# First layer's map turned by TensorE transposes, copied and summed by ScalarE, its maxima taken from SBUF; new order tables

## The chip, the cores and the metric

The kernel runs on one core of one Trainium2 chip (trn2). The metric is the device time of one execution in microseconds; three executions of the kernel before took 2631.88, 2635.39 and 2636.12 us, so the median is 2635.39 us. Engines are named as in the profile: PE is TensorE (PEld its weight loads), DVE is VectorE, ACT is ScalarE, POOL is GpSimd, SP is SyncE.

## The reference

Eight images of 256 channels x 64 x 64 pass through four layers, each of which begins with a group norm or ends in a residual. The part that this case touches is the first:

```python
def _zpool(x):
    return jnp.concatenate([x.max(axis=1, keepdims=True), x.mean(axis=1, keepdims=True)], axis=1)

def _gate(x, w, g, b, m, v):
    z = _zpool(x)                      # max and mean over channels (or over rows, columns)
    y = conv7x7(z, w)                  # 2 planes in, 1 out
    y = (y - m) * g / sqrt(v + EPS) + b
    return x * sigmoid(y)
```

Three such gates are made of the normed image: one pools over the channels (a map of 64 x 64 pixels), two over its columns and its rows. They are mixed with weights that come from small 1-d convolutions and a softmax. The second layer is a 3x3 convolution of 256 to 256 channels with circulant weights, the third scales each channel by a factor out of a wavelet mean and two small matrices, the fourth is window attention (windows of 8 x 8 tokens, 8 heads) with projections q, k, v and out.

## The kernel before

**Layout.** Channels lie on partitions, two halves (`t`) of 128, and one image X stays in SBUF. For each image one stream on each engine, `front`, walks the steps of the list FRONT: `norm0a` to `norm0c` (statistics of the first norm), `reduce0` to `reduce15`, `zpool`, `hwconv`, `hwgate`, `hwrows`, `band0` to `band3`, `bandcopy`, `bandturn`, `hwmean0` to `7`, `logits`, `mix`, `mixturn`, `gate0` to `17`, `norm1a` to `c`, `lift0` to `3`, `conv0.0` to `conv23.1`, `convend`. The attention of the image before, eight rows of windows, is woven between these steps in small pieces, the fills.

**What sets the order.** Every engine runs its instructions strictly in the order in which they are written. The tables FIRST (image 0), TURN (images 1 to 7), AHEAD and LAST_ROWS say which fill letters each engine plays behind each step. On PE Q is one block of a projection (6 matmuls of 512 columns for q, k or out, 12 of 256 for v), S scores, T turning of probabilities (four 128x128 transposes), W weighing of v. On ACT Q takes a projection block out of PSUM, X are eight exponentials, T takes out turned probabilities, K are tokens and residual, O heads. On DVE S adds bias and takes row maxima, T sums the exponentials and inverts the sums (total), A adds the attention's output, K makes the low halves of tokens, U takes one block of X's row maxima (L1742) or column maxima (L1749), which the gates over rows and columns need. POOL sums rows and columns (R), and normalises probabilities (N).

**The channel pooling.** In `reduce0` to `reduce15` each of the 32 pairs of rows (128 pixels) is turned so that pixels lie on partitions. Gn (named `g_raw` and `l0c` in the profile) is the normed image; ACT writes it in quarters (L1082), once `gn_coef` is there, that is, once DVE has done L1453 at the end of `norm_c`. For each pair PE multiplies two blocks of Gn with `ident_mean`, the 128x128 identity with a further column that holds 1/C, so that the turned block and the block's channel mean come out of one matmul (L1986, 129 columns, two PSUM banks in turn). DVE takes the maximum of each pair over 256 channels from PSUM (L1531); PE may write pair j once pair j-2's maximum is done. After the last two pairs DVE adds up the 32 means (L1533). `hwconv` (L2001, twenty small matmuls) waits for these sums; ACT makes tanh of it (L1088), DVE s3 (L1550), PE turns it back (L2007), and the band matmuls (L1958, L1962) follow once DVE has also scaled the rows' and columns' maxima and sums (L1536 to L1544, `z_ready`).

**Setup.** Three absolute maxima over partitions, which scale the fp16 weights, are taken by POOL's `partition_all_reduce`.

## Time and profile before

| | us |
|---|---|
| median of three executions | 2635.39 |
| the profiled execution | 2639.28 |
| its span | 2637.5 |
| around the span | 1.78 |
| PE busy | 2268.7 (86%) |
| DVE busy | 2210.3 (84%) |
| ACT busy | 1550.4 (59%) |
| POOL busy | 1445.6 (55%) |
| image 3: from its first norm matmul to that of image 4 | 301 |

The profiled execution is 3.9 us above the median. Image 0 has no attention beside it, images 1 to 7 have; after the front of image 7 the attention of that image runs alone until the end. The busy shares are averages over stages in which different engines are the limit, so the stretches of one image are what has to be read.

### The profile page before, as it was taken

Reading aid. Unit: us, or ns where it says so; the run is one execution under the profiler, and the core shown is the slowest. Engines: PE = TensorE matmul, PEld = TensorE weight load, DVE = VectorE, ACT = ScalarE, POOL = GpSimd, SP = SyncE. Lnnn points to the kernel's source line nnn. Section 1 sums busy time; section 2 is a strip of 40 time slices with the busy share of each in tenths; the row PEclk is TensorE's granted clock in tenths of the full one; section 3 lists DMA queues with packets and bytes.
Section 4 is the critical chain, followed back from the end, with each engine's and each line's share of the span. In section 5 each row is a group of like instructions: output and inputs, shape, how many; then the busy total and the mean of one; then the engine's idle time right before and its main releaser. Section 6 shows DMA issues by size and latency. Waiting matters only on the chain. (4 is left out here: it accounts for less than half of the span.)

```text
span 2637.5 us, 67221 instructions
## 1 busy us (share of the span) xinstructions
PE 2268.7 (86%) x27686; PEld 1345.1 (51%) x27686; DVE 2210.3 (84%) x3721; ACT 1550.4 (59%) x3574; POOL 1445.6 (55%) x1150
## 2 busy tenths in 40 slices
PE   0558669898989989899989989899898989899897
PEld 0423346454745556455654557455664556545554
DVE  8988958888887988889898898879888888878665
ACT  1222046656765577645775567755766567755775
POOL 4315643466645583457735584466834676456455
PEclk9869879998999999999999999999999999999999
DMA  5400501022310231023311231104311223101221
GB/s 161 141 2 17 182 3 43 25 89 81 98 42 34 97 113 50 26 73 105 90 38 44 97 114 42 34 33 136 90 42 34 81 89 98 34 33 49 66 66 42
DMA packets 126065, 180.36 MB, mean 68 GB/s; under 512 B 72624, under 2 KB 114368, under 8 KB 115648
## 3 DMA queue, kind: packets, MB, share of 16 engines
q1 hardware_dynamic: 125760, 176.07, 21.3%
q8 instruction: 219, 3.59, 0.6%
q14 instruction: 86, 0.70, 0.1%
HBM read 103.15 MB, written 72.86 MB: 67 GB/s over the span
## 5 line engine op out<-in xcount | busy, mean ns | idle before, releaser
L2088 PE MATMUL F<-g_raw,cw_hi 128*128 128x512 f16 x2304 | 695.8, 384 | 17.5 <-DVE X L1497 8.7
L917 POOL TENSOR_TENSOR xs<-xs,rec 128x512 f32<-128x512 f32 x256 | 290.9, 1151 | 535.8 <-DVE rec L1864 534.5
L1206 ACT ACTIVATE xs<-xs,mx 128x64 f32<-128x64 f32 x1792 | 444.5, 334 | 40.3 <-DVE mx L1854 39.9
L2088 PE MATMUL F<-g_raw,cw_lo 128*128 128x512 f16 x1152 | 441.6, 383 | 0.0
L2088 PEld LDWEIGHTS F<-g_raw,cw_hi 128*128 128x128 f16 x2304 | 222.3, 98 | 282.3 <-issue 15.0
L1211 ACT ACTIVATE xs<-PTR 128x512 f32<-128x512 f32 x256 | 151.1, 590 | 214.8 <-PE PTR L2189 214.7
L902 POOL TENSOR_TENSOR tmp<-X,uw 128x512 f32<-128x512 f32 x128 | 175.9, 1391 | 130.7 <-DVE X L1699 93.4
L932 POOL TENSOR_TENSOR ot_lo<-ot,ot_hi 128x512 f16<-128x512 f32 x128 | 148.8, 1184 | 176.2 <-ACT ot_hi L1225 174.5
L1843 DVE TENSOR_TENSOR xs<-SP,bias 128x1024 f32<-128x1024 f32 (+2 forms) x192 | 159.8, 860 | 96.1 <-PE SP L2179 55.3
L1426 DVE SCALAR_TENSOR_TENSOR g_raw<-l0c,gn,g_raw 128x512 f16<-128x512 f32 x192 | 179.0, 975 | 51.6 <-ACT g_raw L1064 35.6
L2147 PE MATMUL QP<-tok_hi,qkv_hi 128*128 128x512 f16 x470 | 180.7, 385 | 34.6 <-ACT qq L1187 14.4
L1187 ACT ACTIVATE qq<-QP,q_bias,q_scale 128x512 f32<-128x512 f32 x118 | 91.6, 776 | 178.7 <-PE QP L2147 178.6
L1862 DVE TENSOR_REDUCE sums<-xs 128x16 f32<-128x1024 f32 x128 | 154.9, 1210 | 45.2 <-ACT xs L1201 24.1
L2088 PEld LDWEIGHTS F<-g_raw,cw_lo 128*128 128x128 f16 x1152 | 113.2, 98 | 141.0 <-issue 4.0
L2147 PE MATMUL QP<-tok_lo,qkv_hi 128*128 128x512 f16 x470 | 179.5, 382 | 0.0
L2189 PE MATMUL PTR<-ident,xs 128*128 128x128 f32 x1024 | 159.9, 279 | 22.8 <-ACT xs L1211 12.2
L2147 PE MATMUL QP<-tok_hi,qkv_lo 128*128 128x512 f16 x470 | 179.2, 381 | 0.0
L1986 PE MATMUL F<-ident,g_raw 128*128 128x129 f32 x1024 | 148.7, 290 | 35.0 <-ACT g_raw L1082 20.3
L1854 DVE TENSOR_REDUCE mx<-xs 128x16 f32<-128x1024 f32 x128 | 156.1, 1220 | 13.7
L2179 PE MATMUL SP<-kk,qq 32*64 32x64 f32 x8192 | 154.6, 224 | 11.2 <-issue 5.5
L1986 PEld LDWEIGHTS F<-ident,g_raw 128*128 128x128 f32 x1024 | 131.9, 198 | 55.6 <-DVE Z L1531 24.1
L2189 PEld LDWEIGHTS PTR<-ident,xs 128*128 128x128 f32 x1024 | 123.0, 143 | 68.7 <-POOL xs L917 31.9
(334 smaller groups left out, 5538.8 us busy)
## 6 DMA issues: line engine op xcount, KB each, us to landing
scratch_x<-X SPq DMA_DIRECT2D x32, 1024.0 KB, 4.8
xs<-scratch_x SPq DMA_DIRECT2D x56, 508.0 KB, 3.4
out_x<-xs SPq DMA_DIRECT2D x56, 508.0 KB, 2.8
X<-in_x SPq DMA_DIRECT2D x25, 1024.0 KB, 6.1
l0c<-scratch_t SPq DMA_DIRECT2D x8, 1876.0 KB, 9.0
l0c<-in_x SPq DMA_DIRECT2D x7, 1024.0 KB, 5.1
l0c<-scratch_t SPq DMA_DIRECT2D x8, 640.0 KB, 11.1
l0c<-scratch_t SPq DMA_DIRECT2D x8, 576.0 KB, 12.1
```

What stands on the lines that cost most here:

```text
L902: G.tensor_tensor(rows_view(tmp[:, 2 + m % 2, :]), rows_view(X[:, co, lo:lo + CHUNK]), uw[:, :].unsqueeze(1).to_broadcast([P, ROWS, W]), A ...
L917: G.tensor_tensor(keyed(sc[:, u % DEEP, :]), keyed(sc[:, u % DEEP, :]), rec[:, u % DEEP, :].unsqueeze(2).to_broadcast([P, 8, TOK]), ALU.mu ...
L1206: last = S.activation(keys, keys, ACT.Exp, bias=mx[:, u % DEEP, i:i + 1])
L1426: V.scalar_tensor_tensor(vin[:, slot(half, comp), 1, t, :, 1:1 + W], rows_view(src[:, t, :]), g_r[:, t:t + 1], vin[:, slot(half, comp), 0, ...
L1843: return V.tensor_tensor(windows(sc[:, buf:buf + 2, :])[:, :, w0:w1_, :], windows(SP[:, :, :])[:, :, w0:w1_, :], bias[:, kind, :, :, :].re ...
L1854: V.tensor_reduce(mx[:, buf:buf + 2, :].rearrange("p a k -> p (a k)"), sc[:, buf:buf + 2, :].rearrange("p a (k m) -> p (a k) m", m=TOK), A ...
L1862: seq.link(V.tensor_reduce(both(sums), sc[:, buf:buf + 2, :].rearrange("p a (k m) -> p (a k) m", m=TOK), AX.X, ALU.add))
L1986: last = T.matmul(turned_pair(j)[:, t, :], Gn[:, t, P * j:P * j + P], ident_mean[:, :], start=True, stop=True)
L2088: last = T.matmul(F[:, n % 2, :], wgt[:, ci, C3 * comp + dx, P * co:P * co + P], win[which], start=(ci == 0 and dx == 0 and j == 0), stop= ...
L2147: last = T.matmul(out_bank, wgt[:, ci, P * oc:P * oc + P], tk[:, ci, :], start=(j == 0), stop=(j == 5))
L2179: last = T.matmul(SP[TOK * h2:TOK * h2 + TOK, hs, 256 * cg + TOK * w:256 * cg + TOK * w + TOK], qq[rows, cg, win], kk[rows, cg, win], star ...
L2189: last = T.transpose(PTR[:, P * b:P * b + P], sc[:, u % DEEP, P * b:P * b + P], ident[:, :])
```

## The change

Four things change. The map is turned by `T.transpose` (L1994 in the new file) with the plain identity, so the mean column is gone. ACT copies every turned pair from PSUM to SBUF (new line L1070), two pairs to each of two scratch buffers in turn, and with the copy writes the pair's sum over 256 channels (`accum_out`); DVE takes the maxima of two pairs at a time from SBUF (L1531) and at the end multiplies the 32 sums by 1/C (L1534). PE may write pair j once ACT has copied pair j-2; ACT may overwrite a scratch buffer once DVE has taken its maxima; `hwconv` waits for the scaling. In the setup, DVE spreads each of the three maxima over 128 columns, PE turns them, and DVE reduces from PSUM. All order tables are new.

```diff
-                        if f in ("reduce0", "reduce2", "reduce4", "reduce6"):
-
-                            q = int(f[6:]) // 2
+                        if f.startswith("reduce"):
+                            if f == "reduce0" and img == 0:
+                                act.wait_ge(pads_zero, 3)
+                            for j in range(2 * int(f[6:]), 2 * int(f[6:]) + 2):
+                                act.wait_ge(f_tr, at(f_tr, j + 1))
+                                if j >= 4 and j % 2 == 0:
+                                    act.wait_ge(f_max, at(f_max, j // 2 - 1))
+                                S.activation(junk[j // 2 % 2][:, C * (j % 2):C * (j % 2) + C], turned_pair(j), ACT.Copy,
+                                             accum_out=Z3[:, 1, 2 + j:3 + j]).then_inc(f_sum, 1)
+                        if f in ("norm0c", "reduce1", "reduce3", "reduce5"):
+
+                            q = int(f[6:]) // 2 + 1 if f != "norm0c" else 0
                             act.wait_ge(gn_coef, at(gn_coef, 1))
...
-                        for j in range(2 * i, 2 * i + 2):
-                            dve.wait_ge(f_tr, at(f_tr, j + 1))
-                            V.tensor_reduce(Z3[:, 0, 2 + j:3 + j], turned_pair(j)[:, :, 0:P], AX.XY, ALU.max).then_inc(f_max, 1)
-                            if j >= PAIRS - 2:
-                                V.reduce_sum(Z3[:, 1, 2 + j % 2:2 + PAIRS:2], pair_means(j % 2), AX.X).then_inc(f_sum, 1)
+                        dve.wait_ge(f_sum, at(f_sum, 2 * i + 2))
+                        V.reduce_max(Z3[:, 0, 2 + 2 * i:4 + 2 * i], junk[i % 2].rearrange("p (a n) -> p a n", a=2),
+                                     AX.X).then_inc(f_max, 1)
+                        if i == PAIRS // 2 - 1:
+                            V.tensor_scalar(Z3[:, 1, 2:2 + PAIRS], Z3[:, 1, 2:2 + PAIRS], 1.0 / C, None,
+                                            ALU.mult).then_inc(mean_set, 1)
...
                             if j >= 2:
-                                pe.wait_ge(f_max, at(f_max, j - 1))
+                                pe.wait_ge(f_sum, at(f_sum, j - 1))
                             else:
-                                pe.wait_ge(mean_set, 1)
                                 pe.wait_ge(gn_coef, at(gn_coef, 1))
                             for t in range(CT):
-                                last = T.matmul(turned_pair(j)[:, t, :], Gn[:, t, P * j:P * j + P], ident_mean[:, :],
-                                                start=True, stop=True)
+                                last = T.transpose(turned_pair(j)[:, P * t:P * t + P], Gn[:, t, P * j:P * j + P], ident[:, :])
...
-                    pe.wait_ge(f_sum, at(f_sum, 2))
+                    pe.wait_ge(mean_set, at(mean_set, 1))
...
-AHEAD = {"SP": {}, "POOL": {"N": 4, "O": 1, "R": 22}, "ACT": {"K": 1, "O": 1, "T": 4, "X": 2}, "DVE": {"A": 4, "E": 1, "T": 2, "U": 8}, "PE": {"Q": 2, "T": 4, "W": 2}}
+AHEAD = {"SP": {"L": 1}, "POOL": {"N": 4, "O": 1, "R": 22}, "ACT": {"O": 1, "T": 4, "X": 2}, "DVE": {"A": 4, "E": 1, "T": 2}, "PE": {"Q": 2, "T": 4, "W": 2}}
```

Where the tables move work, three places matter. The first is ACT at the start of the reduce stretch of image 3; Gn is `g_raw<-X,gn` (L1082, after L1077), exponentials are L1206 (after L1201). Before:

```order
L1169 ACTIVATE tok<-xs,coef 128x512
L1172 ACTIVATE tok_hi<-tok 128x512
L1082 ACTIVATE g_raw<-X,gn 128x1024 x2
L1206 ACTIVATE xs<-xs,mx 128x64 x8
L1187 ACTIVATE qq<-QP,q_bias,q_scale 128x512
L1082 ACTIVATE g_raw<-X,gn 128x1024 x2
L1187 ACTIVATE qq<-QP,q_bias,q_scale 128x512
L1211 ACTIVATE xs<-PTR 128x512
```

And now:

```order
L1164 ACTIVATE tok<-xs,coef 128x512
L1167 ACTIVATE tok_hi<-tok 128x512
L1172 ACTIVATE xs<-xs,coef 128x512
L1201 ACTIVATE xs<-xs,mx 128x64 x8
L1077 ACTIVATE g_raw<-X,gn 128x1024 x2
L1182 ACTIVATE qq<-QP,q_bias,q_scale 128x512
L1070 ACTIVATE raw,Z<-F 128x256 x2
L1070 ACTIVATE ytj,Z<-F 128x256 x2
L1077 ACTIVATE g_raw<-X,gn 128x1024 x2
L1070 ACTIVATE raw,Z<-F 128x256 x2
L1182 ACTIVATE qq<-QP,q_bias,q_scale 128x512
```

A residual (L1172) and eight exponentials stand ahead of the first quarter of Gn now, and the copies stand between the quarters.

The second is DVE behind the last maximum of the map, in the same image, up to s3 (L1550, after L1552). Before:

```order
L1531 TENSOR_REDUCE Z<-F 128x1
L1533 TENSOR_REDUCE Z<-F 128x16
L1749 TENSOR_REDUCE Z<-X 128x32
L1862 TENSOR_REDUCE sums<-xs 128x16
L1864 RECIPROCAL rec<-sums 128x16
L1742 TENSOR_REDUCE Z<-X 128x16 x2
L1749 TENSOR_REDUCE col_max<-X 128x32 x2
L1536 TENSOR_SCALAR r<-gn 128x2
```

And now:

```order
L1531 TENSOR_REDUCE Z<-ytj 128x2
L1534 TENSOR_SCALAR Z<-Z 128x32
L1744 TENSOR_REDUCE Z<-X 128x16
L1864 TENSOR_REDUCE sums<-xs 128x16
L1866 RECIPROCAL rec<-sums 128x16
L1751 TENSOR_REDUCE col_max<-X 128x32 x2
L1538 TENSOR_SCALAR r<-gn 128x2
```

Three blocks of X's maxima stand behind the last one of the map, where five stood; ahead of it there are twelve, where eight were.

The third is PE just ahead of and behind the first matmuls of the convolution (L2088, after L2095) of image 1; L2154 (after L2161) is the first matmul of a v projection block, which has twelve. Before, ahead of the convolution:

```order
L2154 MATMUL QP<-qkv_lo,tok_hi 128x256
L2179 MATMUL SP<-kk,qq 64x64 x32
L2189 MATMUL PTR<-ident,xs 128x128 x4
L2208 MATMUL O<-xs,vv 32x64 x64
L2088 MATMUL F<-g_raw,cw_hi 128x512 x2
```

And now, where the projection block stands behind the convolution's first nine matmuls:

```order
L2215 MATMUL O<-xs,vv 32x64 x32
L2186 MATMUL SP<-kk,qq 64x64 x32
L2095 MATMUL F<-g_raw,cw_hi 128x512 x2
L2095 MATMUL F<-g_raw,cw_lo 128x512
L2095 MATMUL F<-g_raw,cw_hi 128x512 x2
L2095 MATMUL F<-g_raw,cw_lo 128x512
L2095 MATMUL F<-g_raw,cw_hi 128x512 x2
L2095 MATMUL F<-g_raw,cw_lo 128x512
L2161 MATMUL QP<-qkv_hi,tok_hi 128x256
```

One block of v has moved from ahead of the convolution into it; the number of blocks in an image's turn is unchanged.

## Rows read from the trace of the kernel before

**Rows 1.** The page, busy time of each engine over the span.
```profile
PE 2268.7 (86%) x27686; PEld 1345.1 (51%) x27686; DVE 2210.3 (84%) x3721; ACT 1550.4 (59%) x3574; POOL 1445.6 (55%) x1150
```

**Rows 2.** Windows: stretch, length, PE, PEld, DVE, ACT, POOL busy, clock, DMA, GB/s.
```profile
953.00:1254.00 301.00, 278.57 (x3455) 164.73 (x3455) 262.09 (x439) 195.62 (x471) 174.83 (x138) 0.98 0.22 70
...
958.70:1001.70 43.00, 42.36 (x507) 31.73 (x508) 40.06 (x61) 34.49 (x73) 39.98 (x34) 0.95 0.41 124
...
954.00:1010.00 56.00, 53.30 (x739) 38.31 (x740) 51.58 (x89) 42.84 (x90) 47.62 (x44) 0.92 0.36 105
...
355.00:391.30 36.30, 32.44 (x321) 25.68 (x322) 21.94 (x46) 25.52 (x48) 7.29 (x7) 0.90 0.00 1
...
77.70:118.70 41.00, 24.91 (x146) 21.70 (x146) 37.70 (x70) 9.78 (x13) 23.36 (x21) 0.98 0.65 206
```

**Rows 3.** Lines, whole span: the map's turning and what is like it.
```profile
L1986 PE MATMUL F<-ident,g_raw 128*128 128x129 f32 x1024 | 148.7, 290 | 35.0 <-ACT g_raw L1082 20.3
...
L1531 DVE TENSOR_REDUCE Z<-F 128x1 f32<-128x256 f32 x256 | 101.2, 415 | 26.2 <-PE F L1986 24.1
L1716 DVE TENSOR_REDUCE y<-tmp 128x8 f32<-128x512 f32 x128 | 86.4, 675 | 7.0 <-POOL tmp L902 7.0
L1092 ACT ACTIVATE ytj<-F 128x256 f32<-128x256 f32 x8 | 3.1, 384 | 5.4 <-PE F L1962 5.4
L1571 DVE DVE_READ_ACCUMULATOR2_ANT part<- 128x1 f32 x128 | 10.5, 82 | 0.0
```

**Rows 4.** Timeline of PE: start, length, instructions, idle before.
```profile
660.63 3.51 PE L1986 MATMUL F<-ident,g_raw 128*128 128x129 f32 x24
663.98 0.38 PE L2147 MATMUL QP<-tok_hi,qkv_hi 128*128 128x512 f16 x1
...
669.76 0.60 PE L2189 MATMUL PTR<-ident,xs 128*128 128x128 f32 x4
670.19 0.38 PE L2147 MATMUL QP<-tok_hi,qkv_hi 128*128 128x512 f16 x1
```

**Rows 5.** Timeline of ACT, image 3.
```profile
958.77 2.37 ACT L1082 ACTIVATE g_raw<-X,gn 128x1024 f32<-128x1024 f32 x2 [0.34 <-DVE gn L1453]
961.05 2.01 ACT L1206 ACTIVATE xs<-xs,mx 128x64 f32<-128x64 f32 x8
...
1000.50 0.76 ACT L1187 ACTIVATE qq<-QP,q_bias,q_scale 128x512 f32<-128x512 f32 x1
```

**Rows 6.** Timeline of DVE, image 3.
```profile
958.59 0.15 DVE L1453 SCALAR_TENSOR_TENSOR gn<-F,gn 128x2 f32<-128x2 f32 x1
...
998.97 1.93 DVE L1749 TENSOR_REDUCE Z<-X 128x32 f32<-128x1024 f32 x1
...
1002.30 2.28 DVE L1742 TENSOR_REDUCE Z<-X 128x16 f32<-128x1024 f32 x2
1004.50 3.73 DVE L1749 TENSOR_REDUCE col_max<-X 128x32 f32<-128x1024 f32 x2
1008.15 0.15 DVE L1536 TENSOR_SCALAR r<-gn 128x2 f32<-128x2 f32 x1
...
1009.72 0.17 DVE L1550 TENSOR_SCALAR s<-s 128x32 f32<-128x32 f32 x1
```

**Rows 7.** Timelines of PE and DVE at the start of the convolution, image 3.
```profile
1091.68 0.28 PE L2154 MATMUL QP<-qkv_hi,tok_hi 128*128 128x256 f16 x1
...
1093.10 1.16 PE L2179 MATMUL SP<-kk,qq 32*64 32x64 f32 x64
...
1096.87 0.60 PE L2088 MATMUL F<-g_raw,cw_hi 128*128 128x512 f16 x2
...
1093.64 1.42 DVE L1426 SCALAR_TENSOR_TENSOR g_raw<-l0c,gn,g_raw 128x512 f16<-128x512 f32 x2 [0.95 <-ACT g_raw L1064]
```

**Rows 8.** Timeline of DVE in the reduce stretch of image 0.
```profile
110.54 0.96 DVE L1342 TENSOR_TENSOR qq<-qq 128x256 f32<-128x256 f32 x1
...
117.89 0.41 DVE L1531 TENSOR_REDUCE Z<-F 128x1 f32<-128x256 f32 x1
```

More of the change, by code:

```diff
@@ L349, in build @@
         g_ready = sem("g_ready", 8)
-        mean_set = sem("mean_set")
         f_tr = sem("f_tr", 32)
-        f_max = sem("f_max", 32)
+        f_max = sem("f_max", PAIRS // 2)
+        mean_set = sem("mean_set", 1)
         z_ready = sem("z_ready", 1)
@@ L358, in build @@
         s12_ready = sem("s12_ready", 1)
-        f_sum = sem("f_sum", 2)
+        f_sum = sem("f_sum", PAIRS)
         raw_sums = sem("raw_sums", 4)
@@ L469, in build @@
         mask = tok_lo[:, :, :].rearrange("p t n -> p (t n)").bitcast(fp32)[:, 0:4 * TOK].rearrange("p (y m) -> p y m", y=4)
+        peaks_wide = (prt_flat[:, 3 * C + P:3 * C + 2 * P], ot[:, :, :].rearrange("p a n -> p (a n)")[:, 3 * C:3 * C + P])
+        peaks_turned = (PTR[:, 2 * P:3 * P], PTR[:, 3 * P:4 * P], QP[:, P:2 * P])
         def setup_banks(n):
@@ L1918, in setup @@
                     pe.wait_ge(consts_in, 16 * len(small))
+                    pe.wait_ge(setup_max, 1)
+                    T.matmul(peaks_turned[0], peaks_wide[0], ident[:, :], start=True, stop=True).then_inc(setup_gmax, 1)
+                    yield "peak"
                     pe.wait_ge(wrow_in, 16)
@@ L1936, in setup @@
                     yield "value shift"
+                    for i in range(2):
+                        pe.wait_ge(setup_max, 2 + i)
+                        T.matmul(peaks_turned[1 + i], peaks_wide[i], ident[:, :], start=True, stop=True).then_inc(setup_gmax, 1)
+                    yield "peaks"
                     pe.wait_ge(bias_rev_in, 16 * HEADS * WS)
```

56 lines of the change are left out of this document (24 added, 32 removed), and 125 rows, old and new, of tables (FIRST, TURN).

## The prediction

> **What bounds the kernel now.** The page's first part is read first: PE is busy for 86% of the span, DVE for 84%, ACT 59%, POOL 55% [rows 1]. Two engines are full on average, so a change that relieves one can leave the time where it is, and only a stretch can say which. The windows come next: a whole image takes 301 us, with 278.6 us of PE and 262.1 of DVE [rows 2]. The stretch that the change touches is the map's turning: from the first quarter of Gn to the tanh of the channel gate, 958.7 to 1001.7 in image 3, PE is busy for 42.4 of 43 us, DVE for 40.1, ACT for 34.5 [rows 2]. PE sets the pace there, but DVE is only 3 us behind it. The lines say the same: DVE's maxima of the map waited 26.2 us in the whole run, nearly all for the turning matmul, and that matmul waited 35.0 us, most of it for Gn at the start [rows 3].
>
> **What PE is relieved of.** Twenty-four records of the turning matmul last from 660.63 to 663.98, 0.14 us each [rows 4]. The count of 1024 is 8 images x 64 blocks x 2 records, so a block costs 0.28 us. The turning of probabilities is a transpose of the same size and type, and four of them pass in 0.43 us, 0.108 each [rows 4]. Thus 64 x (0.28 - 0.108) = 11 us of PE's work go per image, 88 over eight. The row shows the price of a transpose beside that of a matmul with the identity, and the Trainium skill (Perfetto Trace Analysis, Transposes) has the same rule: what is logically a transpose should be issued as one, not as a standard matmul. Read alone, that rule would promise up to 11 us per image, some 2550 us in all; this is one of the rivals, and the sums below speak against it.
>
> **What DVE gains.** It loses 32 maxima from PSUM, 415 ns each alone [rows 3] and about 0.37 in pairs, 11.8 us, and two small sums, 0.3. It gets 16 maxima of 512 elements from SBUF; a reduction of that size takes 675 ns alone [rows 3], about 0.62 in a row, 9.9 us, and a scaling of 0.17. That is 2.0 us less per image. But the table also gives it two more blocks of X's maxima before s3, one row maximum (half of 2.28 us, 1.1) and one column maximum (half of 3.73, 1.9) [rows 6]. From the norm to the band matmuls, 954 to 1010, DVE was busy for 51.6 of 56 us [rows 2]; now it is 51.6 - 2.0 + 3.0 = 52.6. DVE has no large saving to hand on, so the 11 us of PE cannot come back as time in this stretch.
>
> **What ACT gets.** Thirty-two copies of 256 columns with a sum. No row shows one. The copy without a sum, from the same PSUM bank, takes 384 ns alone [rows 3]. Eight exponentials of 64 columns take 2.01 us in a row [rows 5], 0.09 less each than their 0.33 alone, so a copy in a row would be 0.30. The only read-out of an accumulator that is a row of its own takes DVE 82 ns [rows 3]; with that on top of 384 a copy would be 0.47. I take 0.384, between the ends and equal to the nearest row: 12.3 us per image, with 9.6 and 14.9 as ends.
>
> ACT's other work up to its last copy: 34.5 us were busy in the stretch [rows 2]. Two groups of exponentials stand elsewhere or behind the last copy (3.9), three residuals elsewhere (about 2.3), one projection block behind it (0.7, of the 0.76 in [rows 5]), which leaves 27.6. The start moves too: eight exponentials (2.0) and a residual now stand ahead of the first quarter of Gn, less the 0.34 that ACT waited there, so 958.8 becomes 961.1 [rows 5]. DVE's end of the norm (L1453, at 958.6 [rows 6]) is moved behind a total, an addition and two low halves of tokens, to about 960.1, and hides behind that. So the last copy ends at 961.1 + 27.6 + 12.3 + 0.8 of waiting = 1001.8. ACT had 8.5 us of idle time in this stretch, so the copies do not come on top, but they use it all up. The last maximum and the scaling (0.8) end at 1002.6, against 999.0 before: `hwconv` starts 3.5 us later.
>
> **What stands behind it.** In the trace s3 is not limited by the map but by DVE's queue: from the last sum at 998.97 to L1550 at 1009.72 are 10.75 us, filled with five maxima of X, a total and the scaling of the planes [rows 6]. Now three maxima stand there: one column (1.8) and one row maximum (1.1) less, 7.85 us. `hwconv`, tanh and what stands around it on ACT end by about 1006 and are hidden. So s3 comes at 1002.6 + 7.85 = 1010.4, 0.7 us later than before. With 0.30 us per copy ACT would be done at 999, DVE's 52.6 us plus some 2 of unavoidable waits for the norm's matmuls would decide, and s3 would come at 1008.6, 1.1 earlier. With 0.47 it is 1013.0, 3.3 later. Images 2 to 7: 6 x 0.7 = +4.2 us, bounds -6.6 and +19.8.
>
> **Image 1** ran eight maxima less in its front than the others, because AHEAD had them done in image 0's tail; now it runs them all. Its stretch of 36.3 us held 32.4 of PE, 21.9 of DVE and 25.5 of ACT [rows 2]. With the maxima DVE has about 32, PE 21, and ACT 25.5 + 12.3 = 37.8, so ACT decides: +1.5 (bounds -1 and +4). In the tail of image 0 POOL's sums and the step that waits for them stand in the order that they had, so the tail gives nothing for the maxima taken out of it.
>
> **Image 0** has no attention; its stretch is DVE's, 37.7 of 41.0 us busy [rows 2]. It gains the 2 us of cheaper maxima. Setup work of 7.35 us (110.54 to 117.89 [rows 8]) that stood ahead of the last two maxima now stands behind it, which frees `hwconv` but not the scaling behind it on DVE. I take -3 (bounds 0 and -8).
>
> **The other moved pieces.** PE's projection block of v moves from ahead of the convolution into it, 12 matmuls, 1091.68 to 1093.10: 1.4 us [rows 7]. Ahead of the convolution PE was full of fills, and the first operand was there from about 1094.4 while the first matmul came at 1096.87 [rows 7], so the convolution can begin that much earlier: 0, and +1.4 x 7 = +10 if it cannot. The setup's three maxima leave POOL for PE and DVE, below 1 us each way, beside the loads of image 0: 0. AHEAD and LAST_ROWS keep the number of pieces; the tail after image 7: 0, with 3 us either way.
>
> **Sum.** +4.2 + 1.5 - 3 = +2.7 us, so the profiled execution of 2639.3 would become 2642, and the median 2635.4 becomes 2638.
>
> **Rivals.** (A) The copies run in a row at 0.30 us, DVE's waits for PE vanish, and the freed PE takes fills early: -6.6 for six images, -1.2 for image 1, -5 for image 0, about 2622. For it: DVE waited 26.2 us for this matmul [rows 3], and PE is no longer the limit in the stretch. Against: ACT must have almost no idle time, and had 8.5 us of it. More than this, up to the 2550 of all of PE's saving, needs later stretches to profit from fills that PE does earlier; the tables moved only one turning of probabilities into the stretch.
> (B) ACT becomes the bound. The place is `reduce` of images 1 to 7, where PE may be only two pairs ahead of the copies and DVE waits for two of them; every wait of ACT for a projection block or turned probabilities now delays the map, which it did not before. With 0.47 us per copy, or 3 us more of waits, +3.3 x 6 + 4 - 2 = +22 us, 2657. It decides from 2.9 us of delay of the last maximum on, because that is what the two maxima moved ahead leave free on DVE; my own sum is already 3.6 late.
> (C) The block of v in the convolution costs its full 1.4 us: 2638 + 10 = 2648.
> (D) The copies disappear in ACT's idle time and DVE's queue decides as before: no change, 2635.
> (E) The clock: PE now waits in the stretch. With 31 us of work at full clock in 43, even a third of it at 1.2 GHz instead of 2.4 gives 42, what it was. This adds nothing to the sum, and only makes A smaller.
>
> **Chances.** A measurement of this kernel tells 0.2%, some 5 us, from no change. My sum and D, 2630 to 2641, hold 24%; A 36%, with 2% more for all of PE's saving; B 24%; C 14%. So faster 0.38, same 0.24, slower 0.38. The range takes in A with twice its gain and B with a half more: 2608 to 2668. The likeliest case alone is 2632 to 2645.
>
> **What would show it.** Turning records: 512 at about 0.11 us in place of 1024 at 0.14. The copies: 256 of 128x256, at 0.30, 0.38 or 0.47 when in a row, and whether a second record reads the sum out. ACT idle in the stretch of image 3: under 2 us by my sum. PE busy there: about 31 of 43 us. The last maximum 3.5 us later relative to the image's first norm matmul, s3 0.7 later, `band` likewise. If DVE's idle time between the norm and s3 is under 2.5 us, A holds; if DVE's maxima wait for ACT's copies by more than 3 us per image, B holds. The convolution's first matmul should come about 1 us earlier relative to the norm before it, and the stretch last 1.4 us longer. I am wrong if the image period moves by more than 3 us either way, since then a stretch that I counted as unchanged has changed.

## The result, and the profile after

| | before | after |
|---|---|---|
| median, both on the same chip | 2635.76 us | 2664.21 us |
| range of the runs (four each) | 2631.88 to 2638.36 | 2663.29 to 2665.76 |
| the profiled execution and its span | 2639.28, 2637.5 | 2663.29, 2661.1 |
| mean granted clock in the profiled run | 0.956 | 0.951 |

The ratio is 1.0106 with an interval of 1.0093 to 1.0119: the kernel became 28.4 us slower. That lies inside the range on record (2608 to 2668), 4 us below its upper end, but far outside the likeliest case (2632 to 2645).

The first part of the page after, and the group of the turning transposes:

```profile
PE 2237.4 (84%) x27180; PEld 1280.9 (48%) x27180; DVE 2183.2 (82%) x3591; ACT 1636.3 (61%) x4086; POOL 1446.3 (54%) x1146
...
L1994 PE MATMUL F<-ident,g_raw 128*128 128x128 f32 x512 | 101.5, 317 | 91.5 <-ACT raw L1070 38.0
```

Against [rows 1] PE has 31 us and DVE 27 us less to do, ACT 86 us more, and the run is longer. There are 512 records in place of the 1024 of [rows 3], and the time that PE sat idle ahead of them rose from 35.0 to 91.5 us, 68.7 of them now for ACT's copies. The relief of PE was turned into idle time of PE. What the copies cost is in the timeline of ACT in image 3, where one follows the other (start, duration, engine, line, operation, count):

```profile
970.62 0.36 ACT L1070 ACTIVATE raw<-F 128x256 f32<-128x256 f32 x1
970.88 0.19 ACT L1070 ACTIVATION_READ_ACCUMULATOR raw<-F 128x1 f32 x1
970.98 0.36 ACT L1070 ACTIVATE raw<-F 128x256 f32<-128x256 f32 x1
```

The sum is read out by a second record of 0.19 us, of which about 0.10 is beside the copy's own record, so a copy takes 970.98 - 970.62 = 0.36 us in a row. The forecast had 0.384, with 0.30 and 0.47 as ends.

The windows after, image 3: from the first quarter of Gn to the last copy and maxima, norm to band matmuls, and first norm matmul to the logits. Columns as in [rows 2] (bounds, length, busy us of PE, PEld, DVE, ACT and POOL, granted clock, DMA share, GB/s).

```profile
966.70:1009.70 43.00, 32.66 (x417) 20.32 (x417) 39.54 (x45) 41.86 (x129) 37.65 (x33) 0.96 0.39 119
961.40:1017.40 56.00, 42.59 (x596) 26.80 (x593) 51.62 (x70) 52.30 (x149) 46.49 (x44) 0.97 0.32 96
960.40:1049.20 88.80, 73.21 (x1136) 47.72 (x1136) 75.00 (x131) 74.43 (x209) 53.82 (x50) 0.98 0.27 79
```

In the first, ACT is busy for 41.9 of 43 us (before: 34.5 [rows 2]) and PE for 32.7 (before: 42.4). The same stretch up to the logits took 84.8 us before, so 4.0 us are lost there in image 3:

```profile
953.40:1038.20 84.80, 80.56 (x1199) 57.09 (x1199) 74.46 (x146) 64.47 (x147) 54.83 (x51) 0.94 0.28 83
```

Where the time went, by stages, each summed over images 1 to 7 of the two profiled runs. Every length is the distance between two marks that both traces have (for instance the first `hwconv` matmul):

| stage | before | after | difference |
|---|---|---|---|
| first norm matmul to the first turning of the map | 69.5 | 64.9 | -4.6 |
| turning, to `hwconv` | 248.2 | 276.5 | +28.3 |
| `hwconv` to the first band matmul | 91.4 | 79.6 | -11.8 |
| band to `hwmean` | 80.2 | 80.5 | +0.3 |
| `hwmean` to the logits | 102.8 | 118.8 | +16.0 |
| logits to the channel gates | 81.0 | 81.3 | +0.3 |
| gates to the second norm | 256.5 | 256.9 | +0.4 |
| second norm to the convolution | 77.6 | 65.6 | -12.0 |
| convolution | 948.7 | 944.2 | -4.5 |
| end of the convolution to the next image (six) | 132.9 | 147.3 | +14.4 |
| sum | 2088.8 | 2115.6 | +26.8 |

Image 0 is 1.7 us shorter and the tail behind the front of image 7 about 1.5, which leaves the 23.6 us by which the spans differ.

The reader is to see two things. Up to the band matmuls the loss is 28.3 - 4.6 - 11.8 = 11.9 us, 1.7 per image, and the gains ahead of and in the convolution (16.5) would have paid for it. The rest is lost in two stages that the change does not touch in its description, only in its tables: `hwmean` to the logits, and the end of the convolution. Taken together, the stages up to the logits lose 28.2 us, and those behind them win 1.4: what the end of the convolution costs is paid for by the two stages ahead of it.

**`hwmean` to the logits** takes 2.3 us more in every image. The windows of this stage in image 3, before and after, show that most of this is work, moved here from other stages:

```profile
1023.50:1038.20 14.70, 13.66 (x253) 8.25 (x251) 13.46 (x44) 8.91 (x19) 2.04 (x2) 1.00 0.25 74
1032.20:1049.20 17.00, 15.38 (x260) 8.69 (x258) 14.99 (x46) 9.66 (x25) 2.05 (x2) 1.00 0.21 64
```

PE is busy for 1.7 us more (seven records more) and DVE for 1.5 us more; the idle time of PE grew by 0.6 us and that of DVE by 0.8. The number of pieces in an image's turn is unchanged, so other stages have less of them: from `hwconv` to the band, for instance, PE has 13 records fewer and DVE 3.7 us less per image. The difference of a single stage thus holds moved work, and only sums over several stages tell what was lost. DVE's timeline after, image 3, shows the waits:

```profile
1026.98 1.22 DVE L1864 TENSOR_REDUCE sums<-xs 128x16 f32<-128x1024 f32 x1 [4.00 <-ACT xs L1201]
...
1032.38 0.75 DVE L1873 SCALAR_TENSOR_TENSOR xs<-QP,wm,xs 128x512 f32<-128x512 f32 x1 [0.77 <-PE QP L2170]
...
1034.69 0.75 DVE L1873 SCALAR_TENSOR_TENSOR xs<-QP,wm,xs 128x512 f32<-128x512 f32 x1 [0.76 <-PE QP L2170]
1035.36 0.68 DVE L1573 CUSTOM_DVE_ANT_0 raw<-F,g_raw 128x512 f32<-128x512 f32 x1
```

Ahead of the first means of `hwmean` (L1573) stand two additions of an attention's output now, each of which waits 0.8 us for PE's projection, and further ahead, in the stage before (whose length did not change), a sum of exponentials that waits 4.0 us for ACT. Before, the same operation began at 1024.41, 0.9 us after its stage had begun at 1023.5; after, the stage begins at 1032.2 and it comes 3.2 us later:

```profile
1024.41 0.68 DVE L1571 CUSTOM_DVE_ANT_0 raw<-F,g_raw 128x512 f32<-128x512 f32 x1
```

**The clock** falls in stretches where it did not before. The same stretch behind the convolution, in images 3, 1 and 5 after:

```profile
1241.10:1265.80 24.70, 18.83 (x336) 12.66 (x334) 19.48 (x53) 13.84 (x33) 17.77 (x13) 0.86 0.22 74
626.70:653.00 26.30, 20.43 (x338) 13.79 (x335) 19.64 (x53) 14.54 (x36) 17.86 (x13) 0.81 0.21 71
1855.00:1878.10 23.10, 16.18 (x336) 10.92 (x334) 19.49 (x53) 13.82 (x33) 17.25 (x13) 1.00 0.24 80
```

Same work (336 matmuls, give or take records), DVE and ACT busy alike, but PE busy for 2.7 and 4.3 us more and the stretch 1.6 and 3.2 us longer at a granted clock of 0.86 and 0.81. PE's timeline in image 3 shows where it falls:

```profile
1251.57 0.35 PE L2111 MATMUL F<-part,gavg 128*128 128x2 f32 x2 [1.38 <-DVE part L1403]
...
1252.89 0.38 PE L2154 MATMUL QP<-tok_hi,qkv_hi 128*128 128x512 f16 x1
1253.11 0.52 PE L2154 MATMUL QP<-tok_lo,qkv_hi 128*128 128x512 f16 x1
1253.42 0.63 PE L2154 MATMUL QP<-tok_hi,qkv_lo 128*128 128x512 f16 x1
1253.85 0.63 PE L2154 MATMUL QP<-tok_hi,qkv_hi 128*128 128x512 f16 x1
```

Behind PE's waits for the norm's small steps the matmuls of 512 columns follow at 0.43 us (1253.42 to 1253.85) in place of 0.22 (1252.89 to 1253.11): 1.2 in place of 2.4 GHz. In image 5 PE waits the same 1.38 us at this place (to 1865.48) and the matmuls behind it keep to 0.22 us (1866.80, 1867.01, 1867.23), so the wait alone does not explain the fall. The gates are the second such place: images 5 and 6 after, from the gates to the second norm, with the same number of instructions,

```profile
1674.90:1710.40 35.50, 29.46 (x388) 15.60 (x388) 34.94 (x55) 26.71 (x73) 19.41 (x14) 1.00 0.15 46
1978.20:2015.70 37.50, 32.21 (x386) 16.37 (x387) 35.73 (x55) 26.97 (x73) 19.37 (x14) 0.91 0.14 43
```

35.5 us at full clock and 37.5 at 0.91; before, this stage was at full clock in all images (36.6 us). Summed against the same kernel's images at full clock, the extra length is 8.3 us behind the convolution (images 1 to 3), 8.3 in the gates (images 1 to 3, 6 and 7) and 2.8 between `hwconv` and the band (images 4 and 5, 12.4 us at 0.86 against 11.0): some 20 us as an estimate. With each stage taken at the length that it has in an image at or near full clock (the logits are at 0.85 in both, the norm of before at 0.54), an image takes 302.9 us after (9.7 + 39.6 + 10.9 + 11.5 + 17.0 + 11.2 + 35.5 + 9.5 + 134.9 + 23.1) against 301.4 before (10.4 + 35.9 + 12.7 + 11.5 + 14.7 + 11.1 + 36.6 + 11.0 + 135.5 + 22.0): 1.5 us, about 10 in all. The two parts add up to 30 us where 26.8 were measured, so this split is good to a few microseconds only.

### The profile page after: what moved, and what is told of

Same layout as the page of the kernel before. It is cut to its first block, busy times and chain, and to the rows that moved or that the text cites. A ratio compares the mean times of both kernels' runs of the same rounds, so it can differ in the third digit from the quotient of the medians.

```text
span 2661.1 us, 66690 instructions
## 1 busy us (share of the span) xinstructions
PE 2237.4 (84%) x27180; PEld 1280.9 (48%) x27180; DVE 2183.2 (82%) x3591; ACT 1636.3 (61%) x4086; POOL 1446.3 (54%) x1146
## 4 chain that ended last, share of the span: by engine, by line
PE 44%; DVE 29%; ACT 11%; issue 7%; POOL 5%; DMA 2%; SPq 1%; DVEq 0%; ACTq 0%; POOLq 0%
PE F L2095 20%; PE QP L2154 7%; ACT xs L1201 3%; PE SP L2186 3%; DVE xs L1845 3%; DVE g_raw L1427 2%; PE QP L2170 2%; PE QP L2161 2%; PE PTR L2196 2%; DVE mx L1856 2%; DVE stats L1458 2%; DVE raw L1573 2%; DVE ytj L1573 1%; PE O L2215 1%; ACT g_raw L1077 1%
## 5 line engine op out<-in xcount | busy, mean ns | idle before, releaser
L2095 PE MATMUL F<-g_raw,cw_hi 128*128 128x512 f16 x2304 | 692.9, 382 | 14.6 <-DVE cw_lo L1349 7.9
L1201 ACT ACTIVATE xs<-xs,mx 128x64 f32<-128x64 f32 x1792 | 447.4, 336 | 49.3 <-DVE mx L1856 48.0
L2095 PE MATMUL F<-g_raw,cw_lo 128*128 128x512 f16 x1152 | 440.3, 382 | 0.0
L2095 PEld LDWEIGHTS F<-g_raw,cw_hi 128*128 128x128 f16 x2304 | 222.3, 98 | 277.0 <-issue 11.5
L888 POOL TENSOR_TENSOR tmp<-X,uw 128x512 f32<-128x512 f32 x128 | 169.2, 1341 | 138.8 <-DVE X L1701 102.6
L1206 ACT ACTIVATE xs<-PTR 128x512 f32<-128x512 f32 x256 | 151.1, 590 | 115.6 <-PE PTR L2196 114.2
L2154 PE MATMUL QP<-tok_hi,qkv_hi 128*128 128x512 f16 x470 | 186.2, 396 | 40.9 <-DVE xs L1873 32.2
L1427 DVE SCALAR_TENSOR_TENSOR g_raw<-l0c,gn,g_raw 128x512 f16<-128x512 f32 x192 | 172.6, 941 | 50.9 <-ACT g_raw L1050 35.5
L1182 ACT ACTIVATE qq<-QP,q_bias,q_scale 128x512 f32<-128x512 f32 x118 | 91.4, 775 | 156.4 <-PE QP L2154 155.5
L2154 PE MATMUL QP<-tok_lo,qkv_hi 128*128 128x512 f16 x470 | 186.0, 396 | 0.0
L2154 PE MATMUL QP<-tok_hi,qkv_lo 128*128 128x512 f16 x470 | 185.4, 395 | 0.0
L1185 ACT ACTIVATE kk<-QP,bq,gm 128x512 f32<-128x512 f32 x117 | 90.8, 776 | 151.5 <-PE QP L2154 151.5
L2095 PEld LDWEIGHTS F<-g_raw,cw_lo 128*128 128x128 f16 x1152 | 113.0, 98 | 139.2 <-issue 1.4
L1994 PE MATMUL F<-ident,g_raw 128*128 128x128 f32 x512 | 101.5, 317 | 91.5 <-ACT raw L1070 38.0
L811 POOL TENSOR_TENSOR X<-X,raw 128x512 f32<-128x512 f32 x64 | 85.4, 1357 | 167.7 <-DVE ytj L1506 167.7
L2186 PE MATMUL SP<-kk,qq 32*64 32x64 f32 x8192 | 158.6, 228 | 14.7 <-ACT kk L1185 11.7
## 6 DMA issues: line engine op xcount, KB each, us to landing
l0c<-scratch_t SPq DMA_DIRECT2D x8, 640.0 KB, 11.1
```

The lines of the kernel that those rows point to most:

```text
L888: G.tensor_tensor(rows_view(tmp[:, 2 + m % 2, :]), rows_view(X[:, co, lo:lo + CHUNK]), uw[:, :].unsqueeze(1).to_broadcast([P, ROWS, W]), A ...
L1201: last = S.activation(keys, keys, ACT.Exp, bias=mx[:, u % DEEP, i:i + 1])
L1427: V.scalar_tensor_tensor(vin[:, slot(half, comp), 1, t, :, 1:1 + W], rows_view(src[:, t, :]), g_r[:, t:t + 1], vin[:, slot(half, comp), 0, ...
L2095: last = T.matmul(F[:, n % 2, :], wgt[:, ci, C3 * comp + dx, P * co:P * co + P], win[which], start=(ci == 0 and dx == 0 and j == 0), stop= ...
L2154: last = T.matmul(out_bank, wgt[:, ci, P * oc:P * oc + P], tk[:, ci, :], start=(j == 0), stop=(j == 5))
L2186: last = T.matmul(SP[TOK * h2:TOK * h2 + TOK, hs, 256 * cg + TOK * w:256 * cg + TOK * w + TOK], qq[rows, cg, win], kk[rows, cg, win], star ...
```

## The experiments

Twelve kernels ran. They are told by the question they answer. T1 is the theory that the new mechanism itself (load on ACT) makes the kernel slow and the tables can only cover part of it; T2 that the mechanism is good and the tables behind it are at fault; T3 that PE's clock takes back what is gained.

### Which half of the change: h0, h1, e2

h0 takes the kernel before with its tables and replaces the matmul with the identity by transposes; DVE still takes its maxima from PSUM, ACT copies nothing. The channel means are left out (sixteen columns of the map stand in their place).

```diff
-                                last = T.matmul(turned_pair(j)[:, t, :], Gn[:, t, P * j:P * j + P], ident_mean[:, :],
-                                                start=True, stop=True)
+                                last = T.transpose(turned_pair(j)[:, t, :], Gn[:, t, P * j:P * j + P], ident)
```

> The kernel before, old tables, in which the map is turned by transposes without a mean column (the channel means are left out: sixteen columns of the map are read in their place); DVE takes the maxima from PSUM as before and ACT gets nothing. It takes 11 us of PE's work per image away and adds nothing. Theory: DVE, at 40.1 of 43 us, is the next bound, so at most the 26 us that DVE waited for the turning come back in the whole run, -10 to -26 us, about 2617 us. Rival: DVE's waits turn into waits for ACT or POOL, no change, 2635 us.

Measured 2628.00 us, ratio 0.9964 (0.9951 to 0.9977) in ten runs: 8.5 us faster, not the 88 us that PE is relieved of. The reduce stretch takes 33.9 us in place of about 36. This is the rule that the forecast weighed (the Trainium skill, Perfetto Trace Analysis, Transposes: what is logically a transpose should be issued as one): it holds in sign, and a tenth of PE's saving comes back as time. The map's stretch is at full clock in images 2 to 7 of h0, and what PE waits for there in image 3 is DVE's maxima (2.0 us) and ACT's takeovers of projections (1.6).

h1 adds to h0 the means, as two matmuls of a single column for each pair.

```diff
+                            for t in range(CT):
+                                last = T.matmul(pair_means(j % 2)[:, j // 2:j // 2 + 1], Gn[:, t, P * j:P * j + P],
+                                                ident_mean[:, P:P + 1], start=(t == 0), stop=(t == CT - 1))
```

> The kernel before, old tables, with transposes for the map and one further matmul of a single column (the constant 1/C) for each block, which adds the channel mean of both halves in PSUM: PE makes the mean itself and ACT gets nothing. By the rows of single-column matmuls of the kernel (eight in 1.05 us) a column costs about 0.07 to 0.13 us of the 0.17 us that a transpose saves. Theory: 3 to 6 us of PE per image are freed, of which 1 to 2 us show, about 2625 us. Rival: the columns cost what the transposes save, 2635 us or slower.

Measured 2668.94 us, 1.0117 (1.01 to 1.0133). The two groups of PE:

```profile
L1987 PE MATMUL F<-ident,g_raw 128*128 128x1 f32 x1024 | 146.3, 246 | 0.1
...
L1985 PE MATMUL F<-ident,g_raw 128*128 128x128 f32 x512 | 117.4, 315 | 26.0 <-ACT g_raw L1081 20.3 <-DVE Z L1530 5.7
```

A matmul of one column costs nearly as much as one of 129: 146.3 us for 1024 records, against 148.7 for the 1024 records of the matmuls with the identity in the kernel before. The mean cannot stay on PE in this form, so the transposes need somebody else for the sums.

e2 is the other half: the mechanism of before in the new tables (with the pieces of the first norm and the setup placed where that mechanism needs them). Beside TURN, FIRST and LAST_ROWS:

```diff
-AHEAD = {"SP": {}, "POOL": {"N": 4, "O": 1, "R": 22}, "ACT": {"K": 1, "O": 1, "T": 4, "X": 2}, "DVE": {"A": 4, "E": 1, "T": 2, "U": 8}, "PE": {"Q": 2, "T": 4, "W": 2}}
+AHEAD = {"SP": {"L": 1}, "POOL": {"N": 4, "O": 1, "R": 22}, "ACT": {"O": 1, "T": 4, "X": 2}, "DVE": {"A": 4, "E": 1, "T": 2}, "PE": {"Q": 2, "T": 4, "W": 2}}
```

> The kernel before in all its instructions, with the order tables of the changed kernel (two setup steps added for POOL, two taken from PE). Theory 'tables': the loss is made by the new tables, in hwmean (+2.3 us per image) and behind the convolution (+1 to +4.6 us), with -2.3 us given back ahead of and in the convolution; the reduce stretch is bound by PE as before. That gives about +1 to +2 us per image, 2643 to 2650 us. Rival 'mechanism': the loss is made by ACT's copies, so this kernel runs as before, 2636 us. The trace should show hwmean to logits at 17.0 us under 'tables' and at 14.7 under 'mechanism'.

Measured 2799.27 us, 1.0625 (1.0602 to 1.0647). Of the 146 us by which images 1 to 7 grow, 130 are in the reduce stretch and 17 in the norm ahead of it; what the other stages win and lose cancels. Its window in image 3:

```profile
1007.90:1063.20 55.30, 40.60 (x476) 32.01 (x476) 37.89 (x57) 26.79 (x58) 30.40 (x27) 0.89 0.27 78
```

and the waits in it (engine, tile and line, what it waited for: us in total, times, longest):

```profile
PE F L1984 <- DVE Z L1529: 14.1, 6, 3.6
...
DVE Z L1529 <- PE F L1984: 11.6, 12, 3.4
```

PE and DVE wait for each other in turn. The new tables are made for the new mechanism and harm the old one; behind the reduce stretch e2 shows the stage lengths of after (`hwmean` to logits 17.0, second norm to convolution 9.4, convolution 134.9, and 23.1 to 24.7 behind it). So the differences of the stages behind the band, gains and losses, come with the tables and need no copies. That holds for the falls of the clock too: in e2 the gates are at 0.91 and 37.6 to 37.9 us in three images, and the stretch behind the convolution is at 0.86 in two. Both expectations missed, since each took the reduce stretch as unchanged. The converse, the new mechanism in the old tables, was not run.

### What load on ACT costs: c1, c2

c1 is h0 with 32 copies of 256 columns and a sum per image on ACT, which read a constant and for which nobody waits (h0's means are left out as there). The order is that of before.

```diff
+                        if f.startswith("reduce"):
+                            act.wait_ge(gn_coef, at(gn_coef, 1))
+                            for j in range(2 * int(f[6:]), 2 * int(f[6:]) + 2):
+                                if j >= 4 or img:
+                                    act.wait_ge(spare_done, at(spare_done, j - 3))
+                                S.activation(junk[j // 2 % 2][:, C * (j % 2):C * (j % 2) + C], ident_mean[:, 0:1].to_broadcast([P, C]), ACT.Copy,
+                                             accum_out=spare_sum[:, j:j + 1]).then_inc(spare_done, 1)
```

> The kernel before with transposes and no means (as in the run with transposes alone), and on ACT 32 activations of 256 columns with a sum at the places of the copies, which read a constant tile of SBUF and on which no engine waits: ACT's load without its place in the chain of the map. Theory 'load': ACT's queue delays projections, probabilities and exponentials by what it takes (11.5 us into 8.5 us of idle time), +2 to +3 us per image over the run with transposes alone (2628), about 2645 us. Rival 'chain': the loss of the change comes of the map's own chain PE-ACT-DVE and of the order it demands, and load alone costs nothing, 2628 us.

Measured 2689.87 us, 1.0195 (1.0179 to 1.021), that is 62 us above h0, 8 per image. The reduce stretch grows from 33.9 to 42.3 us, 59 us over the seven images; the other stages are as in h0, each within 3 us of its sum over the images. The window of image 3 in h0 first:

```profile
960.70:995.00 34.30, 29.84 (x409) 18.63 (x407) 32.25 (x55) 28.43 (x58) 31.81 (x28) 1.00 0.42 125
```

and in c1, images 3 and 5:

```profile
977.80:1020.40 42.60, 31.84 (x408) 20.57 (x407) 33.06 (x56) 39.97 (x119) 32.56 (x28) 0.92 0.35 108
1596.30:1638.60 42.30, 32.36 (x408) 20.87 (x407) 32.99 (x56) 39.67 (x118) 31.89 (x28) 0.88 0.36 110
```

The waits of PE in image 3 of c1, same stretch, the largest:

```profile
PE SP L2186 <- ACT kk L1198: 3.5, 1, 3.5
...
PE QP L2154 <- ACT kk L1198: 2.4, 1, 2.4
...
PE QP L2161 <- ACT vv L1202: 1.3, 1, 1.3
PE QP L2154 <- ACT qq L1195: 1.1, 2, 0.6
```

ACT's busy time grew by 11.5 us and the stretch by 8.3, although ACT had been idle for 5.9 of the 34.3 us. PE and DVE have the work that they had and wait instead: PE waited for ACT's takeovers of projections (`kk`, `vv`, `qq`) for 1.6 us in h0's stretch and for 8.9 here. The clock fell too, but it isn't the price: images 4 and 5 of c1 both took 42.3 us, at 0.96 and 0.88.

c2 makes 16 such copies per image in place of 32.

```diff
-                            for j in range(2 * int(f[6:]), 2 * int(f[6:]) + 2):
+                            for j in range(int(f[6:]), int(f[6:]) + 1):
```

> As the run with idle copies on ACT, with one activation in each reduce step in place of two: 16 per image, about 5.8 us of ACT. 32 of them made the reduce stretch 8.4 us longer than with transposes alone (33.9 to 42.3 us). ACT was idle for 8.5 us of that stretch before the change. Theory 'idle time absorbs': 5.8 us fit into it, the stretch grows by under 1.5 us, about 2635 us. Rival 'in line': ACT's idle moments are waits between chained steps, so that every microsecond put into its queue delays what waits for ACT; the stretch grows by about half of 8.4, +4.2 us per image, about 2658 us.

Measured 2649.64 us, 1.0054 (1.0035 to 1.0073); the stretch takes 36.8 to 37.7 us. The first 16 copies (6 us of ACT's time) cost some 3 us per image and the next 16 some 5. Neither theory holds pure: idle time of ACT absorbs half of the first and nearly none of the second. This bears T1 out in so far as load on ACT alone, outside the map's chain, costs 62 us in the order of before. After lies 36 us above h0, which fits new tables that hide part of such a price; how much of the 36 is this load was not separated, since after's copies stand in the map's chain and its maxima read SBUF.

### Is the read-out of the sum the bound: e3

e3 leaves the sums out of the copies (the means are then not computed) and is after in all else.

```diff
-                                S.activation(junk[j // 2 % 2][:, C * (j % 2):C * (j % 2) + C], turned_pair(j), ACT.Copy,
-                                             accum_out=Z3[:, 1, 2 + j:3 + j]).then_inc(f_sum, 1)
+                                S.activation(junk[j // 2 % 2][:, C * (j % 2):C * (j % 2) + C], turned_pair(j),
+                                             ACT.Copy).then_inc(f_sum, 1)
```

> The changed kernel with the copies, but without their sums (the channel means are left out and read as what stands in the buffer). Copy and read-out came at 0.36 us each in a row. Theory 'tables': ACT is relieved of about 0.09 us x 32 = 2.9 us per image, the channel gate's matmul comes 2 to 3 us earlier, but s3 stands behind DVE's queue and comes at most 1 us earlier: 2657 to 2664 us. Rival 'ACT is the bound': every microsecond of ACT is one of the image, -3 x 7 = -20 us, about 2643 us.

Measured 2671.96 us, 1.0141 (1.0115 to 1.0167): no gain. The stretch to `hwconv` takes 38.9 us where the clock is full (39.7 after) and 40.2 where it is 0.94, and the clock falls in other stages than after: from `hwconv` to the band it is at 0.86 or 0.87 in six images, 12.3 to 12.7 us in place of 11.0. Without the read-out two copies take 0.66 us, so they come 0.28 us apart in place of 0.36. A shorter copy is worth 0.8 us per image at most, and the total doesn't show it.

### Can the tables be mended: e4, e5, e6, e7, e8

e4 is after with the orders of before between the band and the logits. The entries of TURN that differ, gathered (for ACT likewise):

```diff
-    "DVE": "hwrows": "S", "band0": "T", "band2": "SK", "bandcopy": "A", "bandturn": "KA", "hwmean0": "T"
+    "DVE": "band0": "S", "band2": "STKA", "bandcopy": "K", "bandturn": "A", "hwmean2": "T"
-    "PE": "hwmean0": "TQQT", "hwmean2": "Q", "hwmean3": "TQ", "hwmean4": "W", "hwmean7": "SQW"
+    "PE": "band2": "Q", "hwmean0": "T", "hwmean1": "Q", "hwmean2": "TQW", "hwmean3": "Q", "hwmean4": "T", "hwmean7": "QWS"
```

> The changed kernel with the old order from the row step to the logits: DVE from hwrows to logits, PE from band2 to hwmean7, ACT from hwmean0 to mix; all else as changed. Theory: hwmean falls from 17.0 to 14.7 us since DVE no longer stands in front of two outputs of the attention that PE has not made, -2.3 x 7 = -16 us, 2648 us. Rival: the fills that were put there are needed, and the time comes back in the stretches around it, 2660 to 2664 us.

Measured 2679.31 us, 1.0168 (1.0148 to 1.0189). `hwmean` to the logits falls from 17.0 to 15.6 us, but band to `hwmean` grows from 11.5 to 13.4, and DVE's waits there say why:

```profile
DVE xs L1799 <- PE SP L2140: 3.9, 1, 3.9
```

The row maxima now stand ahead of a score that PE has not done, since it does everything up to s3 later. The wait is moved, and half a microsecond per image is added. The rest of the 15 us above after lies mostly in stages where the clock fell: `hwconv` to the band takes 12.2 to 12.4 us at 0.86 in six images (5.3 us in the sum), and logits to gates 4.0 us more.

e5 takes besides this the orders of before from the mixing to the end of the convolution (nearly all of TURN behind the band). On PE, from `lift0` to `conv0.0` and at `convend`, for instance:

```diff
-        "lift2": "QT", "lift3": "WTQWS", "conv0.0": "Q"
+        "lift0": "TQ", "lift1": "TQST", "lift2": "WW"
...
-        "convend": "EWEQEESEQSEQ"
+        "convend": "TQWTQTQEWEQEESQESE"
```

> As the one with the old order in hwmean, and the old order of all engines from the gate steps to the end of the convolution as well. What is left of the new tables is the reduce stretch up to the bands. Theory: behind the convolution 22.0 us return in place of 23.1 to 26.6 (-14 us over six images, clock and all), and the 1.6 us ahead of the convolution and 0.7 in it are lost again (+14 us): about 2648 us, the same as the one before. Rival: the low clock behind the convolution does not come of the order there, then 2655 us or more.

Measured 2688.47 us, 1.0198 (1.0175 to 1.0221). The stretch behind the convolution is back at 22.0 us, with the clock at 0.93 to 0.98; but second norm to convolution is back at 11.0 as well, the gates at 36.5, the convolution at about 135.5. What the new tables lose behind the convolution, falls of the clock included, they had gained ahead of it (13.7 us won back, 13.6 lost again against e4). The profiled runs of e4 and e5 have the same span (2680.7 and 2679.3 us), though the median of e5 is 9 us higher. T2 falls for this part.

e6 lets PE make the score ahead of the projection at `band0` and DVE take its row maxima ahead of the total; e7 in addition lets PE turn s3 back ahead of a projection block; e8 is e4 with both.

```diff
-    "DVE": "band0": "T", "band2": "SK"      "PE": "band0": "Q", "band1": "S"
+    "DVE": "band0": "S", "band2": "TK"      "PE": "band0": "S", "band1": "Q"
...
-    "PE": "hwgate": "TWTQWQ", "hwrows": "S"
+    "PE": "hwgate": "TWTQW", "hwrows": "SQ"
```

> The changed kernel with two letters swapped in the new table of images 1 to 7: PE makes the second score block of band before the projection block of v (band0 and band1 exchanged), and DVE takes that block's maxima before it waits for the exponentials of the block before (score and total exchanged at band0 and band2). In the changed kernel DVE stood idle 4.0 us there per image. Theory 'order': 2.4 us of that wait are filled, -2.4 x 7 = -17 us, about 2647 us. Rival 'ACT holds it': the work behind is late by ACT's queue and takes the time back, 2660 us or more.

> As the one with the two letters swapped, and on PE the block of v of hwgate goes behind the turning back of s3 and the score block behind it, so that DVE does not wait 1.5 to 3.0 us for the turned s3 (0.4 us before the change). Theory 'order': -1.3 us per image more, about 2638 us. Rival: PE is full between hwconv and band, then it is no faster than the other, 2647 us.

> The changed kernel with the old order of DVE from hwrows to logits, of ACT from hwmean0 to mix, of PE from band2 to hwmean7, and with both score blocks of that stretch early on PE (ahead of the v blocks of hwrows and band0), since in the run with the old order in hwmean DVE waited 3.9 us for the second. Theory 'order': what was lost between the channel gate and the logits (39.5 us, against 39.0 before the change, and 41 in that run) falls to 37, -2 us per image or more, about 2648 us. Rival: this stretch holds work that the copies pushed out of ACT's and DVE's reduce stretch, and no order removes it: 2660 us or more.

Measured 2671.34 (1.0129, 1.0113 to 1.0144), 2667.91 (1.0129, 1.0104 to 1.0155) and 2685.44 (1.0182, 1.0163 to 1.02). In e6 DVE's wait of 4.0 us for ACT falls to 0.7 (image 5) and no stage gets shorter: in its place DVE waits 4.1 us for PE's projections, where it waited 1.5. e7, which adds the earlier turning back of the map to this, is no faster than after either; in e8 the 13.4 and 15.6 us of e4 stand unchanged. So DVE's wait of 4.0 us in the trace of after was not on the path by itself; an order that wins back the 2.3 us wasn't found.

### Does work for PE keep the clock up: k1

k1 lets PE do twelve matmuls of 256 columns whose result nobody reads, in the wait ahead of the norm behind the convolution.

```diff
                         pe.wait_ge(m_dve, at(m_dve, 4 * UNITS))
+                        for i in range(12):
+                            T.matmul(F[:, 0, 0:C], cw_hi[:, 0, i % UTAPS, 0:P], cw_hi[:, 1, i % UTAPS, :], start=True, stop=True)
                         mean(0)
```

> The changed kernel with twelve further matmuls of 256 fp16 columns (1.3 us, their result is not used) on PE behind the convolution, ahead of the excitation's first mean, where PE waits 1.4 us for DVE in every image. In the changed kernel the granted clock fell to 1.2 GHz just behind this wait in images 1 to 3 and the stretch took 24.7 to 26.6 us in place of 23.1. Theory: PE's idle time there sets off the fall; with work in it the clock holds and 8 us return, 2656 us. Rival: the fall comes of something else, or moves to another stretch: 2664 us or slower.

Measured 2665.57 us, 1.0112 (1.0093 to 1.013), the same as after. The stretch behind the convolution of images 1 and 2 shrinks from 26.3 and 26.6 to 24.3 and 25.5 us, the gates of image 1 from 37.6 to 35.5; the clock stays at 1.00 in the stretch of image 3 too, but that takes 24.8 us all the same (24.7 at 0.86 in after), since DVE came late out of the convolution and was busy for 21.1 us of it in place of 19.5; in exchange the gates of image 5 fall to 0.91 and 37.6 us, and the map's stretch of image 6 to 0.93 and 41.3 us. The falls move to other places. T3 is right that they cost time; what sets them off wasn't found. The runs do show with what they come. With the order of before behind the logits (before, h0, h1, c1, c2 and e5) the gates are at full clock in every image, and the stretch behind the convolution takes 22.0 to 22.5 us at 0.93 or more. With the new order there (after, e2, e3, e4, e6, e7, e8 and k1) each run has images with the gates at 0.95 or less and with 24 us or more behind the convolution. So in these two stages the falls belong to the new tables, whether ACT copies or not.

## Why the forecast was right in its first half and wrong in its second

- **PE's relief.** The transposes are 512 records, and four of them, turning two pairs, take 0.50 us (image 3, 989.12 to 989.62). PE is busy for 32.7 of 43 us, where "about 31" was forecast. That the 11 us per image would not come back was right: h0 gives back 8.5 us in all.
- **DVE.** A maximum of 512 elements takes 0.68 us alone, as [rows 3] had for one of that size, and in the 56 us that begin with the norm (961.4 to 1017.4, the second window above) DVE was busy for 51.6 (52.6 forecast).
- **ACT's copies.** 0.36 us measured, 0.384 taken. ACT was busy for 41.9 of 43 us; under 2 us of idle time was forecast.
- **`hwconv` and s3.** Relative to the image's first norm matmul `hwconv` came 3.0 to 4.0 us later in images 2 to 6 (3.5 forecast) and s3 0.4 to 1.5 (0.7 forecast, mean 0.9). The band, forecast "likewise", came 0.6 to 3.7 later: two of the five in the low clock. In image 7, which the forecast counts with these, `hwconv` came 2.4 later and s3 0.2 earlier.
- **Image 1** came out at +4.4 us (+1.5 forecast, +4 the upper bound), 4.1 of it by `hwconv`: ACT decided, as forecast, but at a granted clock of 0.88.
- **Image 0** gained 1.7 us (3 forecast).
- **The block of v** was hidden and more: second norm to convolution is 1.3 to 1.9 us shorter. The convolution, forecast 1.4 longer, is 0.6 shorter in the mean, most of it in image 1. Rival C falls.
- **The period.** The forecast named its own mark: "wrong if the image period moves by more than 3 us either way". From image 1 to 6 the period grew by 4.5, 4.2, 4.4, 5.2, 2.6 and 1.5 us, so the mark was passed in four of six, and for the reason given there: stages counted as unchanged had changed.
- **The step that failed** is "The other moved pieces", and with it the sum "+4.2 + 1.5 - 3": it ends at s3, and all that the tables move behind it was set at 0, though "All order tables are new". `hwmean` to the logits is 2.3 us longer per image, 1.7 of it work that the tables moved there, and behind the convolution 1.1 at full clock, against gains of 1.6, 1.1 and 0.6 ahead of and in the convolution. At s3 an image is 0.9 us late (0.7 forecast), at the logits 4.0. By the lengths near full clock all stages make 1.5 us per image, 10 in all.
- **The second step that failed** is (E), "This adds nothing to the sum". It looked at the stretch in which PE is relieved; the low clock came in others, behind the convolution, in the gates and behind `hwconv`, and is worth some 20 us by the estimate above. The forecast took each stretch's clock as that of before. (Its own sum also comes to 41.3 us, not 42.)
- **Rival B** (2657) came nearest by number. Its place and load are as told: ACT is full in the stretch, and load on ACT alone costs 62 us in the old order (c1). Its mechanism is another, since DVE waited only 1.2 us for ACT's copies in image 3 up to the logits (3 us were the mark): it is PE that waits for ACT, for its copies and, in c1, for the takeovers of projections. That the number lies in the range is in part luck: the range reached that high for rival B's price, and the time came by other ways. Rival A falls: the stretch got longer, and DVE was idle for 4.4 of the 56 us where A wanted under 2.5. D falls with the interval of the ratio.

PE's waits from the first norm matmul to the logits, image 3 of after (columns as in the waits of e2); the second and third are those for the copies:

```profile
PE QP L2154 <- DVE xs L1873: 3.8, 3, 1.8
PE F L1994 <- ACT ytj L1070: 2.7, 5, 0.8
PE F L1994 <- ACT raw L1070: 2.6, 4, 1.0
```

No version that computes the means was found that beats the kernel before.

## What to carry to other kernels

Where a change comes with new order tables, every stage that they touch needs a term of its own, also the ones that the change's words don't name; a sum that ends at the last stage with a new operation is half a sum. When stages are compared afterwards, compare the busy time in them too, since a longer stage may only hold work that another has lost. An in-order engine that others hand work to and fro has little free idle time: here 6 us of work laid into an engine that was idle for 5.9 us of the stretch cost 3.4 us (image 3), and 11.5 us cost 8.3. And work taken from a busy PE becomes idle time first; before it is counted as a gain, ask which engine must be faster for it to come back, and whether the granted clock holds in the stages behind.

## What the runs showed of the hardware

- ACT's copy of 128x256 from PSUM with a sum comes every 0.36 us; the read-out is a record of its own of 0.19 to 0.20 us that partly runs beside the copies around it. Without the sum (e3) the copies come every 0.28 us.
- An fp32 matmul of one column took 246 ns per record in the mean and PE 146.3 us for 1024 of them, nearly as much as those of 129 columns (290 ns, 148.7 us), while a transpose of 128x128 is one record in place of two.
- The granted clock fell to 1.2 GHz for short times in stages that only the tables touch (0.81 and 0.86 over the stretch behind the convolution, 0.91 over the gates). Which stages and images these were differed between kernels that differ in little (after and k1), and one image held the full clock behind the same wait of 1.38 us behind which another lost it.
